# Block sums of a weight matrix made by accumulating transfers instead of subtractions on VectorE and GpSimd

### What does this kernel compute?

```python
pw = x[:, pairs[:, 0]] * x[:, pairs[:, 1]]
tp = x[:, trips[:, 0]] * x[:, trips[:, 1]] * x[:, trips[:, 2]]
feats = jnp.concatenate([x, pw, tp], axis=1)
h = feats @ W + b
mu = jnp.mean(h, axis=-1, keepdims=True)
var = jnp.var(h, axis=-1, keepdims=True)
hn = (h - mu) * jax.lax.rsqrt(var + LN_EPS) * gamma + beta
return jax.nn.relu(hn)
```

### Which lines change?

The four sums of a pair are no longer computed by VectorE and GpSimd. Block B12 is loaded into a buffer X, and GpSimd issues transfers from W that add to what the buffer holds (`accum_op=ALU.add`): T1 = X + B11, T2 = T1 + B22, T4 = T2 + B21, all in X, and T3 = B12 + B22 in a further buffer Y, into which B12 is loaded a second time. A sum is one transfer of all its chunks. Since only additions are made, the signs go into the sums of A and into the scales: `scale` has a column with the difference and one with the negative for each pair. The products run in the order P5, P1, P2, P6, P3, P7, E, P4 instead of P1, P5, P2, P6, P3, P7, E, P4. `w_raw` has 25 places instead of 23.

In the head the bias comes by one transfer, and the first drains add to it instead of to `acc`; the loads of groups and of x are issued at other places, and the two first factors are copied and built at units 0 and 1 instead of behind unit 1. The diff, with blank lines and minor parts left out:

```diff
@@ -102,16 +102,16 @@
 CHUNKS = 5
-RAW = 23
+RAW = 25
 RING = 8
 A_SLOT = {"P1": 0, "P2": 2, "P3": 7, "P4": 3, "P5": 4, "P6": 5, "P7": 6}
 BANK = {"P1": 0, "P6": 0, "P7": 0, "P5": 2, "P3": 2, "P2": 4, "P4": 6}
-SOURCE = {"P1": "B11", "P5": "B12", "P2": "B21", "P6": "B12", "P3": "B22", "P7": "B11", "P4": "B12"}
-OPENS = ("P1", "P5", "P2")
+SOURCE = {"P5": "X", "P1": "B11", "P2": "B21", "P6": "X", "P3": "B22", "P7": "Y", "P4": "X"}
+SUM_OF = {"P5": "T1", "P6": "T2", "P7": "T3", "P4": "T4"}
+OPENS = ("P5", "P1", "P2")
 ONE = D
-BY = {"T1": "DVE", "T2": "DVE", "T3": "POOL", "T4": "POOL"}
 @dataclass
...
@@ -175,23 +172,21 @@
 LATE = [1, 2, 0, 3, 4, 5, 6, 7, 8, 9]
 CAP = 2 * CHUNKS
 LAST = 6
-RINGS = RAW - 3
+RINGS = RAW - 5
 UNITS, LOADS, DRAINS, ADDS = [], [], [], []
 ITEM_FIRST = {}
 KIND_COUNT = {}
 _slot_lo = [0] * RAW
-_slot_t = [0] * RAW
 _ring_user = [None] * RING
 _ring_at = [0]
 _bank_drain = [0] * 8
-_t_count = {"DVE": 0, "POOL": 0}
 def add_load(kind, slots, **what):
     KIND_COUNT[kind] = KIND_COUNT.get(kind, 0) + 1
     LOADS.append(Load(kind, len(UNITS), tuple(slots), count=KIND_COUNT[kind],
-                      after_lo=max(_slot_lo[s] for s in slots), after_t=max(_slot_t[s] for s in slots), **what))
+                      after_lo=max(_slot_lo[s] for s in slots), **what))
     return len(LOADS) - 1
...
@@ -240,28 +235,29 @@
     for _m in range(BT):
         add_drain(_u, _first + _m, _m, _i)
-SUM = {}
+SUM, NEGATIVE = {}, {}
 PAIR_FIRST = []
 for _q, (_i, _k) in enumerate(JOINED):
     _c = min(CHUNKS, tiles_of(_k) // 2)
     _extra = min(tiles_of(_i), CAP) - 2 * _c
-    SUM[_q] = D + 1 + _q
+    SUM[_q], NEGATIVE[_q] = D + 1 + 2 * _q, D + 2 + 2 * _q
     PAIR_FIRST.append(len(UNITS))
     _shift = 3 * (1 - _q % 2) if _c == 2 else 0
     if _q and min(CHUNKS, tiles_of(JOINED[_q - 1][1]) // 2) > 2:
-        _regions = {"B11": _regions["B22"], "B12": _regions["B21"], "B21": _regions["B11"], "B22": _regions["B12"]}
+        _regions = {"X": _regions["B11"], "B11": _regions["B22"], "B21": _regions["B21"], "B22": _regions["Y"],
+                    "Y": _regions["X"]}
     _at = {kind: base + _shift for kind, base in _regions.items()}
     _load = {}
-    for _kind, _g in (("B11", _i), ("B12", _k), ("B21", _i), ("B22", _k)):
+    for _kind, _g in (("X", _k), ("B21", _i), ("B11", _i), ("B22", _k), ("Y", _k)):
         _load[_kind] = add_load(_kind, range(_at[_kind], _at[_kind] + _c), group=_g, chunks=_c)
+    _places = [5 * n + (2 if _c == 2 else 4) for n in range(_extra)]
     if _extra:
-        _load["E"] = add_load("E", range(RINGS, RINGS + _extra), group=_i, e=2 * _c + _extra, n=_extra)
+        _load["E"] = add_load("E", _places, group=_i, e=2 * _c + _extra, n=_extra)
     _last = {}
-    _split = {}
-    for _what in ("P1", "P5", "P2", "P6", "P3", "P7", "E", "P4"):
+    for _what in ("P5", "P1", "P2", "P6", "P3", "P7", "E", "P4"):
         if _what == "E":
             for _n in range(_extra):
-                _u = add_unit("tile", _load["E"], RINGS + _extra - 1 - _n, 1, tiles=(2 * _c + 1 + _n,),
+                _u = add_unit("tile", _load["E"], _places[_extra - 1 - _n], 1, tiles=(2 * _c + 1 + _n,),
                               banks=(4, 5, 6, 7), opens=False)
                 if _n == 0:
                     UNITS[_u].bank_free = max(_bank_drain[6:8])
...
@@ -291,26 +286,14 @@
     for _m in range(2):
         add_drain(_last["P4"], 6 + _m, 2 + _m, ONE if _i < 0 else _i)
-    for _what, _of, _to, _other, _lo in (("T1", "P5", "B12", "B11", None), ("T2", "P6", "B12", "B22", "P5"),
-                                         ("T3", "P7", "B11", "B12", "P1"), ("T4", "P4", "B12", "B21", "P6")):
-        for _at0, _w in widths(_c):
-            _add = Add(_what, _q, _at[_to] + _at0, _at[_other] + _at0, _w, BY[_what], unit=_split[_of, _at0])
-            _add.lo = 0 if _lo is None else _split[_lo, _at0] + 1
-            _add.loads = {"T1": (_load["B11"], _load["B12"]), "T2": (_load["B22"],), "T3": (),
-                          "T4": (_load["B21"],)}[_what]
-            _t_count[BY[_what]] += 1
-            UNITS[_split[_of, _at0]].by, UNITS[_split[_of, _at0]].t = BY[_what], _t_count[BY[_what]]
-            if _what in ("T3", "T4"):
-                _before = UNITS[_split["P6" if _what == "T3" else "P7", _at0]]
-                _add.after = (_before.by, _before.t)
-            ADDS.append(_add)
-    for _kind, _of in (("B11", "P7"), ("B12", "P4"), ("B22", "P3")):
+    for _what, _kind, _g, _half, _before in (("T1", "X", _i, 0, None), ("T2", "X", _k, 1, "P5"),
+                                             ("T3", "Y", _k, 1, None), ("T4", "X", _i, 1, "P6")):
+        ADDS.append(Add(_what, _q, tuple(range(_at[_kind], _at[_kind] + _c)), _g, _half, _c, _load[_kind],
+                        0 if _before is None else _last[_before] + 1))
+    for _kind, _of in (("B11", "P1"), ("B21", "P2"), ("B22", "P3"), ("Y", "P7"), ("X", "P4")):
         for _s in range(_at[_kind], _at[_kind] + _c):
             _slot_lo[_s] = _last[_of] + 1
-    for _s in range(_at["B21"], _at["B21"] + _c):
-        _slot_lo[_s], _slot_t[_s] = _last["P2"] + 1, _t_count[BY["T4"]]
-    for _s in range(RINGS, RINGS + _extra):
+    for _s in _places:
         _slot_lo[_s] = _last["E"] + 1
 PAIR_END = len(UNITS)
...
@@ -548,6 +531,13 @@
         def halves(two):
             return two.rearrange("p h (v b) -> p (h v) b", v=2)
+        HALF = {"B11": 0, "X": 0, "Y": 0, "B21": 1, "B22": 1}
+        def rows_of_chunks(g, c, half):
+            row = w_row(g, 2 * c)
+            return w[row:row + 2 * c * P, :].rearrange("(t h p) o -> p t h o", h=2, p=P)[:, :, half, :]
         def parts_of(kind, n):
             if kind == "two":
...
@@ -618,18 +610,18 @@
                     sp.wait_ge(w_landed[at.kind], 16 * (at.count - 1))
                 if at.after_lo:
                     sp.wait_ge(lo_ready, at.after_lo)
-                if at.kind == "E" and at.count == 1:
+                if at.kind == "Y" and at.count == 1:
                     sp.wait_ge(selected, SELECTED)
-                if at.after_t:
-                    sp.wait_ge(t_ready[BY["T4"]], at.after_t)
-                s0, s1 = at.slots[0], at.slots[-1] + 1
+                    sp.wait_ge(drained, BT)
                 if at.chunks:
-                    row, half = w_row(at.group, 2 * at.chunks), 1 if at.kind[1] == "2" else 0
-                    src = w[row:row + 2 * at.chunks * P, :].rearrange("(t h p) o -> p t h o", h=2, p=P)[:, :, half, :]
+                    sp.dma_start(w_raw[:, at.slots[0]:at.slots[-1] + 1, :],
+                                 rows_of_chunks(at.group, at.chunks, HALF[at.kind])).then_inc(w_landed[at.kind], 16)
                 else:
                     row = w_row(at.group, at.e)
                     src = w[row:row + at.n * P, :].rearrange("(t p) o -> p t o", p=P)
-                sp.dma_start(w_raw[:, s0:s1, :], src).then_inc(w_landed[at.kind], 16)
+                    step = at.slots[1] - at.slots[0] if at.n > 1 else 1
+                    sp.dma_start(w_raw[:, at.slots[0]:at.slots[-1] + 1:step, :], src).then_inc(w_landed[at.kind], 16)
             def load_pack(n):
                 at = next(k for k in LOADS if k.pack == n)
...
@@ -672,14 +664,18 @@
                     sp.dma_start(to[0:LAST_ROWS, 1, :], q_list[at + P:at + P + LAST_ROWS, :]).then_inc(two_in[s], 16)
             sp.dma_start(w_raw[0:D, RAW - 1, :], x_t).then_inc(start_in[0], 16)
+            sp.dma_start(scale[:, :, 0:D], x.rearrange("(m p) d -> p m d", p=P)).then_inc(x_in, 16)
             pair_loads, rest_loads = {}, []
             for n, at in enumerate(LOADS):
                 if at.first >= PAIR_END:
                     rest_loads.append(n)
                 elif n >= len(HEAD):
                     pair_loads.setdefault(at.first, []).append(n)
-            for f in range(SELECTED, 6):
-                gather(f)
+            gather(2)
+            gather(3)
+            sp.dma_start(bias, b.to_broadcast([P, OUT])).then_inc(acc_in, 16)
+            gather(4)
+            gather(5)
             for q, first in enumerate(PAIR_FIRST):
                 for n in pair_loads[first]:
                     load(n)
...
@@ -755,12 +751,12 @@
                     pool.wait_ge(a_ready, BUILT["S", c - 1])
                 two = halves(prod_two(c))
                 a11, a21, a12, a22 = (two[:, k, :] for k in range(4))
-                nc.gpsimd.tensor_tensor(sums[:, 0, :], a21, a22, ALU.add).then_inc(s_ready, 1)
+                nc.gpsimd.tensor_tensor(sums[:, 0, :], a21, a22, ALU.subtract).then_inc(s_ready, 1)
                 nc.gpsimd.tensor_tensor(sums[:, 2, :], a11, a21, ALU.subtract).then_inc(s_ready, 1)
                 pool.wait_ge(s_ready, 4 * c - 3)
                 nc.gpsimd.tensor_tensor(sums[:, 1, :], sums[:, 0, :], a11, ALU.subtract).then_inc(s_ready, 1)
                 pool.wait_ge(s_ready, 4 * c - 1)
```

(110 more changed lines are left out.)

### Where does the old version spend its time?

How to read it: one execution, slowest core, us unless ns; L and a number is a source line. 1 busy time by engine, 2 the same in 40 slices (tenths; PEclk the granted TensorE clock), 3 DMA queues, 4 the chain that set the end, 5 groups by cost and what they waited for, 6 DMA issues and landing times.

```text
span 939.4 us, 10587 instructions
## 1 busy us (share of the span) xinstructions
PE 878.5 (94%) x3758; PEld 708.7 (75%) x3758; DVE 754.3 (80%) x789; ACT 315.3 (34%) x387; POOL 315.6 (34%) x213
## 2 busy tenths in 40 slices
PE   6979988899999899999999999999999999999996
PEld 3757866677787677878787787878787888877885
DVE  2957999989998799798999999898979444455576
ACT  1331333333332333333333333343333331232441
POOL 2420564324636374271635536271506000000000
PEclk9979999999999999999999999999999999999998
DMA  7553145246354543839081745543260323544631
GB/s 215 189 188 107 62 156 184 71 165 207 132 212 161 199 156 126 286 105 325 7 294 64 257 101 192 162 137 130 81 233 19 117 101 114 162 152 134 206 123 45
DMA packets 72894, 142.72 MB, mean 152 GB/s; under 512 B 6873, under 2 KB 6873, under 8 KB 72841
## 3 DMA queue, kind: packets, MB, share of 16 engines
q1 hardware_dynamic: 64553, 121.39, 38.9%
q0 software_dynamic: 4144, 13.57, 3.8%
q10 hardware_dynamic: 4144, 7.08, 2.5%
HBM read 127.40 MB, written 14.61 MB: 151 GB/s over the span
## 4 chain that ended last, share of the span: by engine, by line
PE 47%; DVE 24%; SPq 10%; issue 9%; DMA 8%; ACT 0%; DVEq 0%; POOL 0%; ACTq 0%; POOLq 0%
PE psum L995 16%; PE psum L996 16%; PE psum L997 16%; DVE w_lo L904 14%; SPq L652 10%; DVE acc L931 7%; DMA w_raw<-w 6%; DVE w_raw L921 2%; DMA right<-x_t 2%; DVE a_lo L897 1%; DVE f_lo L897 0%; SPq L632 0%; SPq L641 0%; ACT w_hi L860 0%; POOL prod L747 0%
## 5 line engine op out<-in xcount | busy, mean ns | idle before, releaser
L904 DVE TENSOR_TENSOR w_lo<-w_raw,w_hi 128x1024 fp32r<-128x1024 f32 (+1 forms) x344 | 425.6, 1267 | 93.2 <-ACT w_hi L860 85.3
L995 PE MATMUL psum<-w_hi,a_hi 128*128 128x512 f32 x1130 | 448.2, 397 | 49.5 <-DVE w_lo L904 43.1
L860 ACT CAST w_hi<-w_raw 128x1024 fp32r<-128x1024 f32 (+1 forms) x344 | 280.9, 840 | 562.4 <-PE psum L997 274.7
L996 PE MATMUL psum<-w_lo,a_hi 128*128 128x512 f32 x1130 | 443.4, 392 | 0.0
L997 PE MATMUL psum<-w_hi,a_lo 128*128 128x512 f32 x1130 | 443.1, 392 | 0.0
L995 PEld LDWEIGHTS psum<-w_hi,a_hi 128*128 128x128 f32 x1130 | 214.1, 189 | 113.2 <-DVE w_lo L904 60.3
L785 POOL TENSOR_TENSOR w_raw<-w_raw 128x1024 f32<-128x1024 f32 (+1 forms) x68 | 182.1, 2696 | 328.8 <-DVE w_raw L921 308.4
L931 DVE SCALAR_TENSOR_TENSOR acc<-psum,scale,acc 128x512 f32<-128x512 f32 x300 | 208.9, 743 | 75.6 <-PE psum L997 75.6
L997 PEld LDWEIGHTS psum<-w_hi,a_lo 128*128 128x128 f32 x1130 | 214.1, 189 | 45.4
L996 PEld LDWEIGHTS psum<-w_lo,a_hi 128*128 128x128 f32 x1130 | 214.3, 190 | 43.3
L747 POOL TENSOR_TENSOR prod<-left,right 128x512 f32<-128x512 f32 (+1 forms) x50 | 81.5, 1632 | 43.0 <-DMA right<-x_t 26.6
(11 more groups left out here) (42 smaller groups left out, 107.7 us busy)
## 6 DMA issues: line engine op xcount, KB each, us to landing
w_raw<-w SPq DMA_DIRECT2D x25, 1280.0 KB, 8.7
w_raw<-w SPq DMA_DIRECT2D x14, 1024.0 KB, 13.5
w_raw<-w SPq DMA_DIRECT2D x16, 768.0 KB, 6.5
w_raw<-w SPq DMA_DIRECT2D x23, 512.0 KB, 11.2
q_list<-prod POOLq DMA_DIRECT2D x35, 256.0 KB, 5.9
left<-q_list SPq DMA_DIRECT2D x9, 512.0 KB, 4.0
p_list<-prod POOLq DMA_DIRECT2D x16, 256.0 KB, 5.7
right<-q_list SPq DMA_DIRECT2D x8, 512.0 KB, 5.1
```

The costliest lines, as they stand in the source:

```text
L860: nc.scalar.copy(w_hi[0:rows, unit.ring:unit.ring + unit.width, :], w_raw[0:rows, unit.raw:unit.raw + unit.width, :]).then_inc(hi_ready, 1)
L904: nc.vector.tensor_tensor(w_lo[0:rows, unit.ring:unit.ring + unit.width, :], w_raw[0:rows, unit.raw:unit.raw + unit.width, :], w_hi[0:rows ...
L995: nc.tensor.matmul(psum[:, bank, :], hi, wh, start=start, stop=False, skip_group_check=True)
L996: nc.tensor.matmul(psum[:, bank, :], hi, wl, start=False, stop=False, skip_group_check=True)
```

### How long did it take before?

| what | before |
|---|---|
| median of 3 runs | 940.25 us (939.69 to 940.96) |
| the profiled execution | 941.25 us, span of its trace 939.4 us |
| TensorE matmul (PE) busy | 878.5 us, 94%, 3758 matmuls |
| VectorE (DVE) busy | 754.3 us, 80% |
| ScalarE (ACT) busy | 315.3 us, 34% |
| GpSimd (POOL) busy | 315.6 us, 34% |
| mean granted TensorE clock | 0.988 |
| DMA | 142.72 MB, mean 152 GB/s |

### Did it help?

Change in run time: +18.6%.

The changed kernel took 1115.19 us (median of 4 runs, 1114.08 to 1116.68), the kernel before 940.61 us beside it: a ratio of 1.1856, 95% interval 1.1835 to 1.1877. The change costs some 175 us.

A forecast was written before the change was run, and what follows sets the result against it. From 70 to about 710 us the kernel was taken as bound by TensorE, closely followed by VectorE. 940 - 20 (TensorE's waits) - 2 (head) + 8 (transfer waits) = 926, rounded to 928 us for the DMA load; range 908 to 990.

The forecast's parts named there:

- the direction to which 0.43 was given: Whole kernel: the chance given to slower was 0.43, against 0.52 for faster and 0.05 for the same.
- it fits, at some 80%: First 710 us: 77 MB of extra reads at 332 GB/s, 233 us, fit beside about 340 us of transfers.
- The rival: Accumulating transfers at half rate: first ten pairs need 388 us of transfers, engines starve, 993 us; slower in all 0.43.
- 8 us for whole transfers between products: Mostly first pairs: waits for whole-transfer sums, with T1, T2 and T4 following each other in one buffer, add 8 us.
- The relief of the compute engines: After 70 us: VectorE, freed of subtractions, runs ahead; TensorE gets back 20 of 34 us of low-part waits.
- the head: Start of the kernel: a shorter head gives 2 us.

### Why was the prediction wrong?

The forecast was 928 us, range 908 to 990; measured were 1115.2 us, in the direction to which 0.43 was given.

**The main cause.** The sums moved from VectorE and GpSimd, beside which TensorE was busy for 94% of the time, into transfers that are slow and that products wait for. Without these 64 transfers the kernel took 919.3 us, with them 1115.2 us: they cost 196 us, and what the change gives back elsewhere is 23 us (942.5 to 919.3). Made plain copies of the same bytes at the same points, they left the kernel at 1005.4 us: 110 of the 196 us are the price of adding rather than copying, their larger number of packets included (31,232 against 16,128). The other 86 us remain for copies at full rate.

**The step that failed: "it fits, at some 80%".** The prediction had the 77 MB of extra reads fit beside the transfers of the kernel before, with the DMA busy for 80% of the time. They were charged at 332 GB/s throughout, the rate of the queue with plain loads. For the 15 MB of the extra plain load that holds. For the 61.9 MB of additions the rate was 175 GB/s, and 331 GB/s for the same bytes as copies. The Trainium skill, page "Collectives: The Full Stack", section "The bandwidth ceiling: the fold count and why AG ≠ RS ≠ AR", says of the rings of collectives that an add needs two source reads where a copy needs one, and gives a measured ratio of 1.93 between them. This case's 1.9 is near it, for transfers of another kind; no run here shows the reads. From 500 to 900 us the DMA was busy for 0.96 of the time, and TensorE made 1408 matmuls there, against 1691 before and 1727 with copies. Cutting only T3, for which no other sum waits, to one chunk gave 45 us, nearly all of them in this stage (182 matmuls more, against 23 from 100 to 500 us).

**The rival had the rate and still was too low.** The way to the other side that the prediction named assumed half rate, and that is near what happened. It was priced at 993 us by adding up DMA work, 388 us for the first ten pairs. These pairs took 507 us (from the first pair's first addition at 61.7 us to the eleventh's at 568.4 us), while the DMA was busy for 0.74 of them, 375 us. So the sum of the work was nearly right, and it isn't the time here.

**The second term that was too small: 8 us for whole transfers between products.** The changed pair begins with P5, which needs T1, and T1 can be issued only when the block X has landed; the kernel before began with P1, on a block as it was loaded. T2 stands between P5 and P6, and T4 between P6 and P4. An addition took 12.9 us in the median from issue to landing and 23.9 us at most; a copy 9.0 us, and an addition of a single chunk still 6.7 us. In the pairs of two chunks an addition took 8.9 us, and two products hold TensorE for 5.4 us there. The costly place was the first: of the 122 us that TensorE stood still between 100 and 500 us, 106 us lie ahead of P5, in stops that end 11 to 16 us after T1 was issued, and before that GpSimd waited up to 37.3 us for X. With every addition cut to one chunk, a quarter of the bytes, the kernel took 972.4 us, 53 us more than with none, and 57.6 of TensorE's 60 us of stops in that stage lay ahead of P5 again. These 53 us are the cost of 64 short additions: their landings, and what their 106 us of DMA work (14.6% of 970.4 us, less the stores) does to the other queues; no run separates the two. How the remaining 33 us up to the run with copies split between longer landings and capacity stays open too.

**The terms that held.** The relief of the compute engines was put at 20 us and the head at 2 us, together 22; the run without the transfers shows 23 us for everything but them. That is right as a sum: TensorE's waits for the low parts, of which 20 us were to come back, fell only from 43.1 to 30.0 us in that run, while TensorE's busy time fell from 878.5 to 870.7 us, which the prediction didn't name. By 100 us the changed kernel had made 331 matmuls against 303, and the runs without the transfers 317 and 319, so 3 to 6 us of that is the head. From 500 to 700 us the run without the transfers made 442 and 443 matmuls per 100 us and TensorE never stopped, against 418 and 417 before.

**What was not the cause, and what stays open.** With the transfers gone, it made no difference whether GpSimd kept its 64 waits for loads and splits (919.3 us) or lost them (918.6 us). SyncE's issue of the gathers has 31% of the chain of waits in the changed kernel. With the next pair's X loaded ahead of the gathers the kernel took 1125.8 us, 1% more: GpSimd's waits only moved from the blocks of W to the gathers. But this run leaves the gathers as long as they were. Their 300 issues held SyncE for some 457 us in the changed kernel, 386 us with copies, 312 us with one-chunk additions and 279 us without the transfers, against 261 us before; and from 100 to 500 us SyncE was issuing for 356 of the 400 us, so that the loads of a pair could hardly come sooner (without the transfers 359 us, but for 1651 matmuls instead of 1128). So the gathers get longer with the load on the DMA. How much of the 86 us beyond the price of adding passes through this queue, and how much through the landings, no run isolates.

**The clock took a part.** The granted clock was 0.85 from 100 to 500 us, against 1.00 before, while TensorE stopped there for up to 29.9 us at a time. Matmuls took 0.63 us each at the lower level (1.2 GHz) and 0.39 us at the full one (2.4 GHz), and TensorE's busy time rose from 878.5 to 897.8 us for the same 3758 matmuls. That is 19 of the 174 us by which the span grew. After the stop of 15.2 us that ended at 123.8 us, for instance, the matmuls took 0.63 us until 129.5 us and then 0.39 us again. What the kernel would take at the full clock no run shows.

### What carries over to other kernels?

- Don't price an accumulating transfer by the rate of plain loads: here it cost 1.9 times a copy of the same bytes. Measure one before a kernel is rebuilt around it.
- Put a transfer between two dependent steps only if the work between them is longer than its landing under load, 8.9 us against 5.4 us of work in the short pairs here; and look first at the step that opens a stage, because it waits for a load and then for the addition to it. Adding up DMA work doesn't show this: 375 us of it took 507 us here.
- To see what a mechanism costs, leave out its transfers and keep everything else that can stay: that one run told 196 us of cost and 23 us of gain apart.

### What did the runs show of the hardware?

- VectorE's splits became cheaper although nothing in them changed: the 344 of them took 425.6 us (mean of the large form and the small together 1267 ns) beside GpSimd's subtractions, and 334.1 us (1001 ns) without. With the transfers and TensorE's long waits gone too they still took 351.0 us. VectorE's busy time fell by 168 us in all; its own subtractions had taken 91.4 us (records overlap a little, so that the parts add up to more). The Trainium skill, page "SBUF — State Buffer", section "SBUF: two separate sides", says that VectorE and GpSimd share a pair of ports by an exclusive lock, held against a VectorE operation with two SBUF inputs while GpSimd reads SBUF. The longest split of the changed kernel fits this in part:

```profile
147.16 4.06 DVE L896 TENSOR_TENSOR w_lo<-w_raw,w_hi 128x1024 fp32r<-128x1024 f32 x1 [2.35 <-ACT w_hi L856]
...
147.18 2.96 POOL L743 TENSOR_TENSOR prod<-left,right 128x512 f32<-128x512 f32 x2
```

It took 4.06 us where the median is 1.21 us, and ended 1.1 us after GpSimd's two products, as if it had waited for them; but its record starts 0.02 us before theirs. No run here isolates the ports.

- Issuing an addition held GpSimd for 1488 ns in the median, issuing a copy of the same bytes for 761 ns.
- With the additions, SyncE's plain issues got longer too: the median issue of a gather into `left` took 552 ns, without the transfers 382 ns, and the longest 13.2 us against 6.3 us.
